# Candidate attention on eight cores: the third chunk's row factors ahead of the last chunk's products

### Which function is being tuned?

```
w2 = W2[0]
v_c = W1[:, :d].T @ w2
v_h = W1[:, d:].T @ w2
bias = w2 . b1 + b2[0]
scores = (cand @ v_c)[:, :, None] + (clicked @ v_h)[:, None, :] + bias
scores = where(mask_hist[:, None, :], scores, lowest float)
weights = softmax(scores, axis=-1)
weights = where(mask_cand[:, :, None], weights, 0)
user_vector = einsum('bch,bhd->bcd', weights, clicked)
```

### What was edited?

Three orders and one table entry change. On GpSimd the four instructions of `factors(LAST - 1)` go ahead of `cand_products(LAST)`, and candidate row 1 of the last chunk is no longer among the products: VectorE does it in `cand_dots`, and ScalarE has one `sum_cand` less. On ScalarE `cand_exponentials(LAST - 1)` moves from behind the last chunk's sums and `keep_users(LAST)` to the middle of the four output rows of chunk 1. On VectorE three candidate rows instead of two stand between `place_weights(LAST)` and `times_sum(LAST - 1)`, and `add_sums(LAST)` goes behind the last dot.

```diff
-POOLED_CAND = ((0, 1, 4), (0, 4), (0, 4), (0, 1, 4))
+POOLED_CAND = ((0, 1, 4), (0, 4), (0, 4), (0, 4))
...
                 row_scale(k - 2)
                 cand_products(k - 1)
+            factors(LAST - 1)
             cand_products(LAST)
-            factors(LAST - 1)
             row_scale(LAST - 1)
...
             place_weights(LAST)
-            cand_dots(LAST, 1, 3)
+            cand_dots(LAST, 1, 4)
             times_sum(LAST - 1)
-            cand_dots(LAST, 3, 4)
+            cand_dots(LAST, 4, 5)
             invert(LAST - 1)
+            cand_dots(LAST, 5, None)
             add_sums(LAST)
-            cand_dots(LAST, 4, None)
             take_group(LAST - 1, 1)
...
-                take_users(k - 2, ROWS, PAIRS)
-            sum_cand(LAST, 0)
-            sum_cand(LAST, 1)
+                if k < LAST:
+                    take_users(k - 2, ROWS, PAIRS)
+            take_users(LAST - 2, ROWS, PAIRS - 2)
+            cand_exponentials(LAST - 1)
+            take_users(LAST - 2, PAIRS - 2, PAIRS)
+            for n in range(len(POOLED_CAND[LAST])):
+                sum_cand(LAST, n)
             keep_users(LAST)
-            sum_cand(LAST, 2)
-            cand_exponentials(LAST - 1)
             take_users(LAST - 1, 0, ROWS)
```

### What does the profiler show before the change?

One profiled execution on the slowest core, in us unless ns is written; L12 is line 12 of the kernel. 1 busy time (PEld: TensorE's weight loads), 2 busy tenths in 40 slices (PEclk: granted clock), 3 DMA queues, 4 the chain that ended last, 5 costly groups with the idle time before them and its releaser, 6 DMA issues.

```text
span 47.4 us, 722 instructions; the slowest of 8 cores (44.8 to 47.4 us)
## 1 busy us (share of the span) xinstructions
PE 28.1 (59%) x160; PEld 19.1 (40%) x160; DVE 29.7 (63%) x148; ACT 23.9 (50%) x86; POOL 22.0 (46%) x56
## 2 busy tenths in 40 slices
PE   0998199972999708599955259289099592000000
PEld 0995188952999505157131222072071450000000
DVE  2089470690081999999799789799990098490000
ACT  0560003382244426537479897599397729392000
POOL 4810000980191598698366197791995045300000
PEclk9999999999999999965599955555555555555555
DMA  0192799979998999999999999999996910299991
GB/s 0 21 207 30 215 301 284 195 216 316 346 266 311 360 360 325 349 294 353 349 367 336 318 332 332 256 346 426 415 394 284 374 66 0 83 401 391 415 412 69
DMA packets 4198, 13.16 MB, mean 278 GB/s; under 512 B 610, under 2 KB 1122, under 8 KB 4194
## 3 DMA queue, kind: packets, MB, share of 16 engines
q1 hardware_dynamic: 4000, 13.11, 82.2%
q10 hardware_dynamic: 194, 0.01, 0.2%
HBM read 8.92 MB, written 4.19 MB: 277 GB/s over the span
## 4 chain that ended last, share of the span: by engine, by line
DMA 35%; SPq 15%; DVE 10%; issue 8%; ACT 8%; POOL 7%; PE 6%; ACTq 1%; POOLq 1%; DVEq 0%
DMA cand<-in_cand_dram 35%; SPq L247 8%; ACT out L658 5%; DVE cand L395 4%; PE user_ps L583 4%; SPq L252 4%; POOL pool_product L293 3%; DVE divisor L451 2%; POOL cand L299 2%; SPq L254 1%; PE sums_ps L573 1%; ACT c_factor L651 1%; SPq L256 1%; DVE inv_divisor L456 1%; ACT cand L626 1%
## 5 line engine op out<-in xcount | busy, mean ns | idle before, releaser
L293 POOL TENSOR_TENSOR pool_product<-clicked,v_h 128x256 f32<-128x256 f32 x12 | 8.6, 730 | 11.0 <-ACT v_h L630 5.8
L386 DVE CUSTOM_DVE_ANT_0 product<-clicked,v_ps 128x256 bf16<-128x256 f32 x20 | 7.8, 413 | 5.9 <-DMA clicked<-in_clicked_dram 4.2
L658 ACT ACTIVATE out<-wide_ps,scale 128x256 f32<-128x256 f32 x24 | 9.6, 474 | 1.8 <-POOL scale L325 1.8
L540 PE MATMUL wide_ps<-ones 128*128 128x128 f32 x54 | 9.1, 339 | 1.2 <-POOL ones L272 1.2
L540 PEld LDWEIGHTS wide_ps<-ones 128*128 128x128 f32 x54 | 8.6, 248 | 1.2 <-POOL ones L272 1.2
L395 DVE CUSTOM_DVE_ANT_0 cand<-cand,v_ps 128x256 f32<-128x256 f32 x22 | 8.6, 401 | 0.2 <-DMA cand<-in_cand_dram 0.2
L599 PE MATMUL wide_ps<-user,spread_to 128*128 128x256 f32 x16 | 6.9, 574 | 2.9 <-ACT user L647 2.9
L299 POOL TENSOR_TENSOR cand<-cand,v_c 128x256 f32<-128x256 f32 x10 | 7.2, 730 | 2.4 <-DMA cand<-in_cand_dram 2.4
L583 PE MATMUL user_ps<-clicked,weights 128*32 128x256 f32 x64 | 6.9, 572 | 0.7 <-DVE weights L438 0.7
L620 ACT ACTIVATE product<-pool_product 128x256 bf16<-128x256 f32 x12 | 5.0, 416 | 3.9 <-POOL pool_product L293 3.9
L599 PEld LDWEIGHTS wide_ps<-user,spread_to 128*128 128x128 f32 x16 | 3.8, 265 | 6.5 <-ACT user L647 6.0
(11 more groups left out here) (55 smaller groups left out, 34.7 us busy)
## 6 DMA issues: line engine op xcount, KB each, us to landing
clicked<-in_clicked_dram SPq DMA_DIRECT2D x8, 512.0 KB, 12.1
cand<-in_cand_dram SPq DMA_DIRECT2D x8, 512.0 KB, 18.0
out_dram<-out SPq DMA_DIRECT2D x8, 512.0 KB, 3.7
w_sb<-in_w_dram SPq DMA_DIRECT2D x2, 256.0 KB, 6.9
vectors_sb<-in_vectors_dram ACTq DMA_DIRECT2D x1, 2.0 KB, 1.7
masks_u<-in_masks_dram ACTq DMA_DIRECT2D x1, 8.0 KB, 4.2
bias_terms<-in_b_dram ACTq DMA_DIRECT2D x1, 0.0 KB
```

The costliest lines, as they stand in the source:

```text
L293: nc.gpsimd.tensor_tensor(pool_product[k][:, n, :], clicked_sb[k][:, i, :], v_h[:], ALU.mult).then_inc(h_multiplied, 1)
L386: last = nc.vector.tensor_tensor_reduce(out=product[k][:, i, :], in0=clicked_sb[k][:, i, :], in1=v_h_ps, scale=1.0, scalar=0.0, op0=ALU.mu ...
L540: nc.tensor.matmul(wide_ps[0][:, 0:P], ones[:, 0:P], ones[:, 0:P], start=True, stop=True)
L658: nc.scalar.activation(out_sb[k][:, i, :], wide_of(k, i // ROWS), ACT.Copy, scale=scale[k][:, i:i + 1]).then_inc(users_taken, 1)
```

### What were the times without the change?

| | |
|---|---|
| time, median of 3 runs | 49.77 us (49.41 to 50.17) |
| the profiled execution | 49.08 us |
| span of its slowest core (core 1) | 47.4 us |
| spans of the eight cores | 44.8 to 47.4 us |
| busy: PE, DVE, ACT, POOL | 59%, 63%, 50%, 46% of the span |
| data moved by a core | 13.16 MB, mean 278 GB/s |
| read and written | 8.92 MB and 4.19 MB |

### Faster or slower?

Change in run time: -3.5%.

The changed kernel took 47.74 us in the median of 5 runs (47.57 to 48.54), the kernel before 50.17 in 5 (49.41 to 50.62); the ratio is 0.965, interval 0.960 to 0.971. By the ratio that is 1.7 us off, inside the forecast; by the medians it is 2.4. The two intervals don't meet, so the time of the slowest core says less of this change than either suggests. Two further figures say more.

A forecast was written before the change was run, and what follows sets the result against it. The start of the last store stream, held by chunk 2's output rows waiting for `scale`, bounds the kernel. 1.63 us (earlier output rows) plus 0.1 (VectorE relief) gave 1.7 off 49.77, so 48.1 us; range 47.4 to 49.2.

The forecast's parts named there:

- The exponential's place: ScalarE: chunk 2's exponential stood behind the last chunk's sums and users' copy; moving it starts output rows 1.63 us earlier.
- `c_held` 0.3 us before ScalarE comes to it: GpSimd: chunk 2's `c_held` ends at about 34.5, 0.3 us before ScalarE's exponential starts at 34.85.
- The users' copy is late next: ScalarE: copy starts at 36.92 as before; chunk 2's output rows follow 0.28 later, at 37.20 instead of 38.83.
- 0.96 us from `divisor` to the end of `scale`: VectorE and GpSimd, chunk 2: same distance as before, a dot in between; `scale` done at 36.75 instead of 38.79.
- The second, smaller gain: VectorE: `exponent` and `weights` run faster without GpSimd's products beside them; 0.1 us net, bounds 0 and 0.25.
- The second round and the stream: Chunk 3's steps keep their distances; the last stores follow shifted by 1.7 us, core 7 perhaps gaining only 1.2.
- The laggard engines: Rival: DMA engines still busy with chunk 1's last store delay the last stream; gain 1.1, 48.6 us, chance 0.11.
- that row's move: VectorE: one more dot for the last chunk costs 0.34 us; ScalarE has one sum, 0.40, less.
- the memory's: Rival: memory shared by cores bounds the last stores; 49.4 us, chance 0.13 together with the move doing nothing (49.8).
- The one with ScalarE stuck behind GpSimd: Rival: early exponential waits on GpSimd; gain eaten up from 2.3 us lateness, 50.8 at 3.3; chance 0.06 (50 and above).

The follow-up runs named there:

- e1: Changed kernel with ScalarE's order put back (chunk 2's exponential behind the two sums and the users' copy); 48.76 us against 49.14 before, ratio 1.008.
- e2: Changed kernel with GpSimd's order put back (last chunk's two products ahead of chunk 2's factors); 48.59 us against 49.14 before, ratio 1.005.
- e4: Changed kernel with ScalarE's last candidate sum of chunk 2 ahead of two output rows of chunk 1; 47.66 us against 48.81 before, ratio not given.
- e3: Changed kernel with the last chunk's candidate row 1 back on GpSimd and ScalarE, one VectorE dot less; 48.26 us against 49.14 before, ratio 0.998.
- e7: e6 with chunk 3's exponential ahead of chunk 2's fourth output row on ScalarE; 47.30 us against 48.81 before, ratio 0.962.
- the repeat: Changed kernel measured again on another chip, no edit; 48.14 us against 49.14 before, ratio 0.991 (0.976 to 1.006).
- e5: Changed kernel with VectorE's half of chunks 2 and 3 stored first; 47.35 us against 48.81 before, ratio 0.963.
- e6: Changed kernel with chunk 2's last sum moved ahead on ScalarE and VectorE's halves of chunks 2 and 3 stored first; 46.75 us against 48.81 before, ratio 0.957.
- e11: e8 with chunk 2's `invert` right after `times_sum`, both remaining dots behind it; 47.08 us against 49.68 before, ratio 0.967.
- e10: e6 measured again as its group's anchor, no edit; 47.32 us against 49.68 before, ratio 0.974.
- e8: e6 with two of VectorE's four small `row_top` memsets moved to GpSimd, 148 VectorE instructions; 47.27 us against 49.68 before, ratio 0.968.

### Why was the prediction right?

The path was the one forecast, and the gain came through D. That the ratio of the first five runs gave 1.7, the forecast to the tenth, is in part luck: the spans gave 1.5, and a term that the forecast lacked took 0.25 of that back. Point by point, in the order of its steps.

- **The exponential's place was the wait, and both orders are needed.** Shown, by e1 and e2. The prediction costed the change as one; it did not say that half of it would be worth only 0.3 us.
- **`c_held` 0.3 us before ScalarE comes to it.** This step failed on four of eight cores, where ScalarE waited 0.26 to 0.39. I had let the factors start when VectorE's dots ended; they also need ScalarE's last sum, which ended 0.36 later than the dots on core 5. On core 1 before it happened to be the earlier of the two (33.20 against 33.41). `c_held` so ended 1.37 behind `exponent` on core 5, forecast 0.97. By e4 the failure cost next to nothing, since the users' chain covers it.
- **The users' copy is late next, output rows 0.28 behind it.** Right: 0.27. On core 5 the copy itself was 0.26 late behind row 4's product and sum, a cover of 0.3 that I had counted and the late factors used up. In e3 the same path makes D 0.66 longer, so it is the next bound.
- **0.96 us from `divisor` to the end of `scale`.** Too small: 1.53 on core 5, as `divisor` took 0.40, `c_kept` stood behind GpSimd's second product until 37.29, and `scale` started 0.48 behind the inverse where it had been 0.14 before. `divisor` started 0.55 sooner after `exponent` than I had it (1.68 against 2.23), since `exponent`, `weights` and what follows were quick. The two misses cancel, by luck: `scale` ended 3.21 after `exponent`, forecast 3.18.
- **The second, smaller gain, 0.1.** Its size was off: `user` started 3.06 to 3.32 behind `exponent` where the load was in time, against 3.19 to 3.61 before; the means of these seven cores each are 3.16 and 3.32, so 0.16. `exponent` gave back all it could, but six of eight cores had it at 0.17 already before. With 1.63 that makes 1.79; the mean D of these seven each fell by 1.80.
- **The second round and the stream.** The distances held (1.42 and 1.05). The stream moved with its start (8.93 and 8.89 us from chunk 2's first output row to the end), and e7 shows that its start sets the end. The laggard engines are to be seen (20 GB/s up to 40.0 on core 5) but cost nothing that could be told.
- **A term that was missing:** 0.25 us outside the span (means 1.71 before, 1.95 in the repeat), which e3 gives back when it puts the dot that VectorE took over back on GpSimd. The forecast had that row's move as 0.34 on an engine with time to spare.

So the mean span fell by 1.54 and the time should fall by about 1.3. The first five runs gave more (1.7 by the ratio), the repeat less (1.0 by the medians, 0.4 by the ratio); how much of either is this change cannot be settled from runs whose slowest core is picked by its loads.

Of the rivals, the memory's did not come true here; core 4 of e5 may be a case of it, which is not shown. The one with ScalarE stuck behind GpSimd did, in e2, where the orders don't match: 2.06 us of it, and the time stayed level with before, as the rival's own sum has the gain eaten up at 2.3.

The rule of the Trainium skill, "SBUF — State Buffer", section Who interferes with whom, has `divisor` wait for GpSimd's running product to end. The trace agrees: on core 5 the two ended within 0.05 us of each other. In e2 `exponent` was slow on just the two cores where a product had begun before it (on core 4 at 31.80, `exponent` at 31.82 for 0.73 us), and in the changed kernel, where none runs then, on none.

The best kernel measured is e6 or its variants: e6 has 46.75 us against 48.81, ratio 0.957 (0.950 to 0.964), and e11, with VectorE's count back to 148, 47.08 against 49.68, 0.967 (0.955 to 0.979). They can't be told apart, and e6 again, as e10, had 0.974 (0.964 to 0.984). Putting `place_weights(LAST)` ahead of the last chunk's first dot, so that the users don't wait for its load, was not tried.

### What carries over to other kernels?

Where an in-order engine comes late to a small step whose input is long there, move the step up, but move its producer up on its own engine in the same edit: either move alone gained a fifth of the mean span's 1.5 us. Count every semaphore that the producer waits for, and take the latest on all cores, not on the one shown. When stores end the kernel back to back, gain is made at their start, and the half that is ready first should be issued first.

### What was not expected of the hardware?

The time outside the slowest core's span is not constant: 1.67 to 1.80 us in all runs with 148 instructions on VectorE, 1.89 to 2.02 with 150, and 2.06 to 2.14 in the one kernel that got two more at its start. What happens there is not in the trace. And `scale` can start late behind the `RECIPROCAL` that it waits for. VectorE and GpSimd on core 0 of the changed kernel:

```profile
36.13 0.19 DVE L456 RECIPROCAL inv_divisor<-divisor 128x8 f32<-128x8 f32 x1
```

```profile
35.80 0.20 POOL L321 TENSOR_TENSOR c_kept<-c_factor,keep 128x8 f32<-128x8 f32 x1
36.80 0.20 POOL L325 TENSOR_TENSOR scale<-c_kept,inv_divisor 128x8 f32<-128x8 f32 x1 [0.79 <-ACT cand L626]
```

`scale` needs these two alone, and started 0.48 after the later of them had ended, with GpSimd free in between; in chunk 3 it starts 0.15 after the inverse. It was 0.48 for chunk 2 on all eight cores, and 0.47 to 0.51 in every kernel with 150 VectorE instructions in which a dot follows this inverse. In e1, where the output rows wait for `scale`, it is on the path. But the dot alone doesn't do it: the inverses of chunks 0 and 1 have one behind them too, at 0.15, and so has that of chunk 2 in e8 (here core 0; its code has two lines more, so L456 is L458):

```profile
34.70 0.19 DVE L458 RECIPROCAL inv_divisor<-divisor 128x8 f32<-128x8 f32 x1
34.81 0.36 DVE L397 CUSTOM_DVE_ANT_0 cand<-cand,v_ps 128x256 f32<-128x256 f32 x1
```

```profile
35.03 0.21 POOL L327 TENSOR_TENSOR scale<-c_kept,inv_divisor 128x8 f32<-128x8 f32 x1 [0.46 <-ACT cand L628]
```

There `scale` starts 0.14 after the inverse, as on all cores of e8 and e11 where `c_kept` is not the later of the two. The order at this place is that of e6; what differs are two small memsets at the start of the kernel, done by GpSimd instead of VectorE. The cause is open.
